# Two GIN layers of a graph network: VectorE's next sums moved between a chunk's update and its message, and one ScalarE table set for Ln and Exp

## The chip, the cores and the metric

The kernel runs on one core of one Trainium2 chip. The metric is device microseconds of one execution of the whole program; lower is better.

## What the kernel computes

The reference is a residual graph network over 100,000 nodes with 32 features and 50,000 edges sorted by target. Four graph layers follow one another, each on `relu(layernorm(x))`. The change touches the last one, a GIN (graph isomorphism network) of three layers:

```python
for l in range(NUM_LAYERS):                      # 3
    e = edge_attr @ We[l] + be[l]
    msg = jax.nn.relu(x[src] + e)
    agg = jax.ops.segment_sum(msg, dst, num_segments=n)
    h = (1.0 + EPS) * x + agg                    # EPS = 0
    x = jax.nn.leaky_relu(h @ W[l] + b[l], negative_slope=NEG_SLOPE)
...
x = x + _L3_gnn_ref(h, edge_attr_8, ...)
```

A node that is the target of no edge receives nothing in any layer: its whole way (layer norm, two root matmuls with ELU, layer norm, three 32x32 matmuls with leaky ReLU) depends on no other node. The kernel treats these nodes apart, as a plain "node network".

## The kernel before

The edges lie sorted by target in 49 chunks (`NCH`) of 128 partitions x 8 edges x 32 features. Edge stages before the GIN (`conv1_edges`, `conv2_edges`, `conv3_edges`) have the same chunks; in each, GpSimd gathers source rows with 8 indirect DMAs a chunk (`gather_from`, L954). The last layer is in `last_edges`. This case is about `gin_and_nodes` (L2437), which runs two GIN layers over the 49 chunks (`l`, `c`; `k = l*49 + c` counts on) and weaves the node network into them. Each engine has an order of its own, written out by hand, and engines meet only at semaphores. For each chunk:

- GpSimd gathers `ring` (aggregates at the source rows) up to four chunks ahead; it starts a chunk when `summed` says that the chunk four back has been read. SyncE loads `din` and `own` on the same condition.
- VectorE makes the two sums `agg = S + ring` and `own + din` (L2596, L2597) and raises `summed`.
- TensorE transposes `agg` into `psA` (L2522, waits for `summed`), ScalarE copies that to `aT` (L2553), TensorE multiplies edge attributes into `psE` (L2528) and `aT` into `psD` (L2533).
- VectorE runs `message(l, c)`: from `psD` the new source features `S` and target features `yd` (L2572 to L2577; below this half is called the update), then the message `mm = psE + S`, its ReLU into `T`, and the running segment sum (L1585, L2580, L2583, L1592; below this half is called the message). The next chunk's sums stand behind all of it.
- ScalarE copies the segment sums to rows (`flatten`, L1598), SyncE stores them and `yd`.

`NodeNet` processes its nodes in 25 rounds of two streams. A round is cut in 8 parts, and chunk c gets parts a and b (0 and 1, 2 and 3, 4 and 5, 6 and 7 in turn), so four chunks make a round. Each part is a chain TensorE, ScalarE, VectorE over both streams, and each part needs the one before it. Parts 1 and 4 invert a variance as `exp(-0.5*ln(v))`: Ln at L2371, Exp at L2374. Part a of TensorE stands between the transposes of `agg` and the `psE`, `psD` matmuls, part b behind them. On VectorE both stand behind the sums and ahead of the chunk's `message`.

Of the kernel before, what the change touches and what calls it, by code (L numbers as in the profile page):

```python
# [13 lines left out]
CH = 8  # L14
# [32 lines left out]
def over(ap, axis, n):  # L47

    ap = ap.unsqueeze(axis)
    shape = list(ap.shape)  # L50
    shape[axis] = n
    return ap.broadcast_to(shape)
# [875 lines left out]
def carry_pe(g, pe, c, base, back=False):  # L928
    F = c.F
    pe.wait_ge(c.ask, base + 1)  # L930
    pe.matmul(c.ps[0][0:F, 0:P], c.edge[:, 0, :], g.ident[:, :], start=True, stop=True)
    pe.matmul(c.ps[1][0:F, 0:P], c.edge[:, 1, :], g.ident[:, :], start=True, stop=True).then_inc(c.told, 1)
    pe.wait_ge(c.ask, base + 2)
    s = c.run[:, 1:P + 1] if back else c.run[:, 0:P]
    pe.matmul(c.ps[2][:, 0:F], s, g.ident[0:F, 0:F], start=True, stop=True).then_inc(c.told, 1)
# [14 lines left out]
def gather_from(g, pool, table, idx, ring, c, at, sem):  # L950

    for j in range(CH):
        w = c * CH + j
        pool.indirect_dma_start(out=ring[:, at + j, :], out_offset=None, in_=table,  # L954
                                in_offset=bass.IndirectOffsetOnAxis(ap=idx[:, w:w + 1], axis=0)).then_inc(sem, 16)
# [1481 lines left out]
def gin_and_nodes(g, B, rows_b, S, QB, tabs, out):  # L2437


    N2, NR, NCH = 2 * CH, 4, g.NCH  # L2440
    with Phase(g, "gin") as ph:
        lk, summed, new, turned, flat, done, used = (ph.sem(n) for n in ("lk", "summed", "new", "turned", "flat", "done", "used"))
        eturned, eflat, edone, eused = (ph.sem("ea_" + n) for n in ("turned", "flat", "done", "used"))
# [8 lines left out]
        segs = [Segments(Tag(ph, f"s{l}"), g, B, tabs[l + 1], psX) for l in range(2)]  # L2452
        net = NodeNet(Tag(ph, "n"), g, out, 2)
        parts = lambda l, c: range(2 * (l * (NCH + 1) + c), 2 * (l * (NCH + 1) + c) + 2)
# [3 lines left out]
        @block.gpsimd  # L2458
        def _(pool):
            for l in range(2):  # L2460
                for c in range(NCH):
                    k = l * NCH + c
                    if k >= NR:
                        pool.wait_ge(summed, k - NR + 1)
                    gather_from(g, pool, tabs[l], QB, ring[k % NR], c, 0, got[k % NR])
                segs[l].mend(pool)
# [41 lines left out]
        @block.tensor  # L2508
        def _(pe):
            pe.wait_ge(net.cleared, net.NS)  # L2510
            for l in range(2):
                for c in range(NCH):
                    k, cols = l * NCH + c, slice(c * CH, (c + 1) * CH)
                    a, b = parts(l, c)
                    if k:
                        pe.wait_ge(eflat, k)
                    pe.transpose(psX[0:8 * 13, 384:512], rows_b[:, cols, :].rearrange("p t f -> p (t f)"), g.ident[:, :]).then_inc(eturned, 1)
                    pe.wait_ge(summed, k + 1)
                    if k:
                        pe.wait_ge(flat, k)  # L2520
                    for q in range(4):
                        ins = pe.transpose(psA[:, q * P:(q + 1) * P], agg[k % 2][:, 4 * q:4 * q + 4, :].rearrange("p t f -> p (t f)"), g.ident[:, :])  # L2522
                    ins.then_inc(turned, 1)
                    net.tensor(pe, a)
                    pe.wait_ge(eflat, k + 1)
                    if k >= 2:
                        pe.wait_ge(eused, k - 1)
                    pe.matmul(psE[:, (k % 2) * 256:(k % 2) * 256 + 256], eT[k % 2][:, :], g.we[l + 1][:, :], start=True, stop=True).then_inc(edone, 1)  # L2528
                    pe.wait_ge(flat, k + 1)
                    if k:  # L2530
                        pe.wait_ge(used, k)
                    for q in range(4):
                        ins = pe.matmul(psD[:, q * P:(q + 1) * P], aT[k % 2][:, q * P:(q + 1) * P], g.w3[l][:, :], start=True, stop=True)  # L2533
                    ins.then_inc(done, 1)
                    net.tensor(pe, b)
                carry_pe(g, pe, segs[l].c, 0)
                for j in parts(l, NCH):
                    net.tensor(pe, j)

        @block.scalar  # L2540
        def _(act):
            for l in range(2):
                for c in range(NCH):
                    k = l * NCH + c
                    a, b = parts(l, c)
                    act.wait_ge(eturned, k + 1)
                    if k >= 2:
                        act.wait_ge(edone, k - 1)
                    act.copy(eT[k % 2][:, :], psX[0:8 * 13, 384:512]).then_inc(eflat, 1)
                    act.wait_ge(turned, k + 1)  # L2550
                    if k >= 2:
                        act.wait_ge(done, k - 1)
                    act.copy(aT[k % 2][:, :], psA[:, :]).then_inc(flat, 1)  # L2553
                    net.scalar(act, a)
                    if c:
                        segs[l].flatten(act, c - 1)
                    net.scalar(act, b)
                segs[l].flatten(act, NCH - 1)
                for j in parts(l, NCH):
                    net.scalar(act, j)  # L2560

        @block.vector
        def _(v):
            link = Link(v, lk)
            for st in net.streams:
                v.memset(st.x[:, :, :], 0.0).then_inc(net.cleared, 1)

            def message(l, c):
                k, cols, seg = l * NCH + c, slice(c * CH, (c + 1) * CH), segs[l]
                b = k % 2  # L2570
                v.wait_ge(done, k + 1)
                v.tensor_tensor(e[:, :, :], psD[:, :].rearrange("p (t f) -> p t f", f=D), over(g.gbias[:, l, :], 1, N2), ALU.add).then_inc(used, 1)  # L2572
                v.wait_ge(used, k + 1)
                link(v.scalar_tensor_tensor(S[:, cols, :], e[:, 0:CH, :], 0.01, e[:, 0:CH, :], ALU.mult, ALU.max))
                if k >= 2:
                    v.wait_ge(kept[b], 16 * (k // 2))
                v.scalar_tensor_tensor(yd[b][:, :, :], e[:, CH:N2, :], 0.01, e[:, CH:N2, :], ALU.mult, ALU.max).then_inc(new, 1)  # L2577
                seg.open(v, link, c)
                v.wait_ge(edone, k + 1)
                v.tensor_tensor(mm[:, :, :], psE[:, b * 256:b * 256 + 256].rearrange("p (t f) -> p t f", f=D), S[:, cols, :],  # L2580
                                ALU.add).then_inc(eused, 1)
                v.wait_ge(eused, k + 1)
                link.inc(v.tensor_scalar(seg.into(c), mm[:, :, :], 0.0, None, ALU.max))  # L2583
                seg.scan(v, link, c)
                v.wait_ge(new, k + 1)

            for l in range(2):
                for c in range(NCH):
                    k, cols = l * NCH + c, slice(c * CH, (c + 1) * CH)
                    if c:  # L2590
                        message(l, c - 1)
                    v.wait_ge(got[k % NR], 16 * CH * (k // NR + 1))
                    v.wait_ge(dgot[k % NR], 32 * (k // NR + 1))
                    if k >= 2:
                        v.wait_ge(turned, k - 1)
                    link.inc(v.tensor_tensor(agg[k % 2][:, 0:CH, :], S[:, cols, :], ring[k % NR][:, :, :], ALU.add))  # L2596
                    link(v.tensor_tensor(agg[k % 2][:, CH:N2, :], own[k % NR][:, :, :], din[k % NR][:, :, :], ALU.add))  # L2597
                    v.sem_inc(summed, 1)  # L2598
                    for j in parts(l, c):
                        net.vector(v, j)  # L2600
                message(l, NCH - 1)
                segs[l].close(v, link)
                for j in parts(l, NCH):
                    net.vector(v, j)
# [237 lines left out]
```

## Time and profile before

| | us |
|---|---|
| median of 3 runs (6975.15 to 6994.7) | 6987.55 |
| the profiled execution, whole | 6977.61 |
| its span | 6975.8 |
| VectorE busy | 4465.6 (64%) |
| GpSimd busy | 4446.9 (64%) |
| TensorE busy | 2345.1 (34%) |
| ScalarE busy | 1620.8 (23%) |

The shares are means over stages with different limits. `gin_and_nodes` takes the stretch from about 4795 to 6450 us, and what the change is worth must be read there. In the profile L-numbers are lines of the kernel; DVE is VectorE, ACT ScalarE, PE TensorE, POOL GpSimd. PEclk or "clock" is the granted TensorE clock as a share of 2.4 GHz.

### The profile page before, as it was taken

Reading aid. Unit: us, or ns where it says so; the run is one execution under the profiler, and the core shown is the slowest. Engines: PE = TensorE matmul, PEld = TensorE weight load, DVE = VectorE, ACT = ScalarE, POOL = GpSimd, SP = SyncE. Lnnn points to the kernel's source line nnn. Section 1 sums busy time; section 2 is a strip of 40 time slices with the busy share of each in tenths; the row PEclk is TensorE's granted clock in tenths of the full one; section 3 lists DMA queues with packets and bytes.
Section 4 is the critical chain, followed back from the end, with each engine's and each line's share of the span. In section 5 each row is a group of like instructions: output and inputs, shape, how many; then the busy total and the mean of one; then the engine's idle time right before and its main releaser. Section 6 shows DMA issues by size and latency. Waiting matters only on the chain. (4 is left out here: it accounts for less than half of the span.)

```text
span 6975.8 us, 40171 instructions
## 1 busy us (share of the span) xinstructions
PE 2345.1 (34%) x7897; PEld 1521.6 (22%) x7897; DVE 4465.6 (64%) x8496; ACT 1620.8 (23%) x2808; POOL 4446.9 (64%) x4334
## 2 busy tenths in 40 slices
PE   0000000005223300036666774333555555555322
PEld 0000000004111100024444663332233223332111
DVE  9939998995455899568886886764444444444111
ACT  0000000213011201012222333553444434443000
POOL 7777774777777187776535775776444354442777
PEclk9999999999555655566667886656777777776555
DMA  1111110111897034033322444774333332331111
GB/s 43 28 38 28 28 28 19 23 22 41 120 117 109 22 92 107 12 73 75 71 53 45 64 66 70 103 103 68 54 59 56 52 57 54 55 59 42 52 48 39
DMA packets 646156, 400.37 MB, mean 57 GB/s; under 512 B 357904, under 2 KB 603573, under 8 KB 645672
## 3 DMA queue, kind: packets, MB, share of 16 engines
q0 software_dynamic: 138304, 79.39, 16.9%
q1 hardware_dynamic: 488316, 291.24, 14.4%
q10 hardware_dynamic: 19306, 27.35, 1.1%
q14 instruction: 166, 1.35, 0.1%
q8 instruction: 64, 1.05, 0.1%
HBM read 221.09 MB, written 179.22 MB: 57 GB/s over the span
## 5 line engine op out<-in xcount | busy, mean ns | idle before, releaser
L954 POOL DMA_INDIRECT gin_ring<-tab,QB x784 | 753.0, 961 | 734.2 <-DVEq L2598 507.6
L954 POOL DMA_INDIRECT c_ring<-tab,QB x784 | 770.9, 983 | 259.5 <-issue 238.4
L1709 PE MATMUL c_psU<-spline,c_hzT 97*128 97x288 f32 x1568 | 589.8, 530 | 93.4 <-DVE c_V L1664 89.0
L1475 POOL DMA_INDIRECT nodes<-H,a_out x392 | 439.6, 1121 | 183.9 <-issue 118.2
L954 POOL DMA_INDIRECT l_ring<-in_x_dram,a_own x376 | 430.3, 1144 | 188.8 <-issue 114.3
L954 POOL DMA_INDIRECT c_ring<-a_tab,b_place x392 | 387.8, 989 | 209.2 <-issue 114.7
L954 POOL DMA_INDIRECT sort_ring<-xe_tab,b_place x392 | 433.1, 1105 | 122.7 <-issue 119.2
L954 POOL DMA_INDIRECT l_ring<-agg_tab,QA x392 | 403.6, 1030 | 140.3 <-issue 118.8
L954 POOL DMA_INDIRECT sort_ring<-in_x_dram,sort_raw x392 | 412.7, 1053 | 120.3 <-issue 119.2
L2644 POOL DMA_INDIRECT out_dram<-out_rowr,out_idxr x392 | 385.1, 982 | 145.8 <-issue 123.2
L1709 PEld LDWEIGHTS c_psU<-spline,c_hzT 97*128 97x128 f32 x1568 | 370.3, 252 | 243.8 <-ACT c_hzT L1719 80.2
L1696 PE MATMUL c_psT<-ident,c_hz 128*96 128x128 f32 x784 | 155.0, 348 | 767.8 <-DVE c_hz L1655 767.1
L1664 DVE TENSOR_TENSOR c_V<-c_psU,W 128x576 f32<-128x576 f32 x392 | 289.7, 754 | 126.4 <-PE c_psU L1709 93.7
L2407 DVE SCALAR_TENSOR_TENSOR gin_nhT<-gin_nps,gin_ninv 128x512 f32<-128x512 f32 x100 | 64.4, 686 | 429.0 <-ACT gin_ninv L2374 429.0
L2522 PE MATMUL gin_psA<-ident,gin_agg 128*128 128x128 f32 x392 | 109.2, 434 | 592.5 <-DVEq L2598 592.5
L1696 PEld LDWEIGHTS c_psT<-ident,c_hz 128*96 128x96 f32 x784 | 112.3, 160 | 822.3 <-DVE c_hz L1655 804.1
L1670 DVE TENSOR_REDUCE c_T<-c_V 128x64 f32<-128x576 f32 x392 | 283.7, 745 | 0.0
L2688 DVE TENSOR_SCALAR out_idxr<-b_out 128x8 int32 (+1 forms) x49 | 8.4, 171 | 419.8 <-DMA out_dram<-out_rowr,out_idxr 419.8
L1920 PE MATMUL c_psD<-root,c_aT 128*128 128x128 f32 x784 | 155.6, 361 | 316.3 <-ACT c_aT L1910 316.3
L1719 ACT COPY c_hzT<-c_psT 96x512 f32<-96x512 f32 x196 | 112.6, 581 | 524.2 <-PE c_psT L1696 524.1
L2430 DVE SCALAR_TENSOR_TENSOR gin_nhT<-gin_nr 128x512 f32<-128x512 f32 x150 | 104.8, 699 | 195.7 <-ACT gin_nr L2393 195.7
L1920 PEld LDWEIGHTS c_psD<-root,c_aT 128*128 128x128 f32 x784 | 140.3, 263 | 340.2 <-ACT c_aT L1910 335.3
(623 smaller groups left out, 7986.1 us busy)
## 6 DMA issues: line engine op xcount, KB each, us to landing
tab<-c_rows SPq DMA_DIRECT2D x147, 128.0 KB, 3.1
a_tab<-l1s_rows SPq DMA_DIRECT2D x49, 304.0 KB, 2.8
x_lin<-c_ring SPq DMA_DIRECT2D x49, 256.0 KB, 2.8
c_din<-dst_lin SPq DMA_DIRECT2D x98, 128.0 KB, 2.8
c_ring<-tab SPq DMA_DIRECT2D x98, 128.0 KB, 3.2
c_ring<-tab,QB POOLq DMA_INDIRECT x784, 3.6
dst_lin<-c_yd SPq DMA_DIRECT2D x98, 128.0 KB, 3.2
c_xin<-x_lin SPq DMA_DIRECT2D x98, 128.0 KB
```

The lines of the kernel that those rows point to most:

```text
L954: pool.indirect_dma_start(out=ring[:, at + j, :], out_offset=None, in_=table, in_offset=bass.IndirectOffsetOnAxis(ap=idx[:, w:w + 1], axis ...
L1475: pool.indirect_dma_start(out=g.nodes2, out_offset=bass.IndirectOffsetOnAxis(ap=A.out[:, w:w + 1], axis=0), in_=Z[:, w, :], in_offset=None ...
L1664: v.tensor_tensor(self.V[n % 3][:, :, :, :], self.psU[i % 2][:, :, 0:288].rearrange("p t (o j) -> p t o j", j=9), over(self.W01[:, at:at + ...
L1670: v.tensor_reduce(self.seg.into(c)[:, 2 * i:2 * i + 2, :], self.V[n % 3][:, :, :, :], AX.X, ALU.add).then_inc(self.added, 1)
L1696: ins = pe.transpose(self.psT[n % self.nT][0:3 * D, t * P:(t + 1) * P], self.hz[c % 2][:, 4 * u + t, :, :].rearrange("p k f -> p (k f)"), ...
L1709: ins = pe.matmul(self.psU[i % 2][:, t, 0:288], self.hzT[c % 2][:, (2 * i + t) * P:(2 * i + t + 1) * P], w[:, :, :].rearrange("p o j -> p ...
L1719: act.copy(self.hzT[c % 2][0:3 * D, u * 512:(u + 1) * 512], self.psT[n % self.nT][0:3 * D, :]).then_inc(self.flat, 1)
L1920: ins = pe.matmul(o[:, q * P:(q + 1) * P], self.aT[c % 2][:, q * P:(q + 1) * P], w[:, :], start=bias is None, stop=bias is None, skip_grou ...
L2407: v.scalar_tensor_tensor(st.hT[:, :], st.ps2[:, :], 0.0, st.inv[:, :], ALU.max, ALU.mult).then_inc(st.by_dve, 1)
L2430: v.scalar_tensor_tensor(st.hT[:, :], st.r[:, :], 0.01, st.r[:, :], ALU.mult, ALU.max).then_inc(st.by_dve, 1)
L2522: ins = pe.transpose(psA[:, q * P:(q + 1) * P], agg[k % 2][:, 4 * q:4 * q + 4, :].rearrange("p t f -> p (t f)"), g.ident[:, :])
L2644: pool.indirect_dma_start(out=out, out_offset=bass.IndirectOffsetOnAxis(ap=idxr[b][:, j:j + 1], axis=0), in_=rowr[b][:, j, :], in_offset=N ...
```

## The change

Four edits, all in `gin_and_nodes`:

1. VectorE's `message` is split in `update` and `message`. The next chunk's sums now stand between them, then part b of the chunk before, then that chunk's message, then part a of the new chunk.
2. TensorE's `psE` matmul of chunk k waits for the message of chunk k-1 (before: k-2).
3. ScalarE flattens the chunk two back instead of one back.
4. One table set with both Ln and Exp is loaded at the start of the stage.

```diff
-                    if k >= 2:
-                        pe.wait_ge(eused, k - 1)
+                    if k:
+                        pe.wait_ge(eused, k)
...
+            act.preload_act_table_set("natural_log_exp_and_others")
...
-                    if c:
-                        segs[l].flatten(act, c - 1)
+                    if c >= 2:
+                        segs[l].flatten(act, c - 2)
                     net.scalar(act, b)
+                segs[l].flatten(act, NCH - 2)
                 segs[l].flatten(act, NCH - 1)
...
-            def message(l, c):
-                k, cols, seg = l * NCH + c, slice(c * CH, (c + 1) * CH), segs[l]
+            def update(l, c):
+                k, cols = l * NCH + c, slice(c * CH, (c + 1) * CH)
...
                 v.scalar_tensor_tensor(yd[b][:, :, :], e[:, CH:N2, :], 0.01, e[:, CH:N2, :], ALU.mult, ALU.max).then_inc(new, 1)
+
+            def message(l, c):
+                k, cols, seg = l * NCH + c, slice(c * CH, (c + 1) * CH), segs[l]
+                b = k % 2
                 seg.open(v, link, c)
...
                     if c:
-                        message(l, c - 1)
+                        update(l, c - 1)
...
                     v.sem_inc(summed, 1)
-                    for j in parts(l, c):
-                        net.vector(v, j)
+                    if c:
+                        net.vector(v, parts(l, c - 1)[1])
+                        message(l, c - 1)
+                    net.vector(v, parts(l, c)[0])
+                update(l, NCH - 1)
+                net.vector(v, parts(l, NCH - 1)[1])
                 message(l, NCH - 1)
```

VectorE before, from a chunk with parts 4 and 5 to the first part of the next. `nhT<-nps,ninv` (L2407) is part 4, the two L2430 rows are part 5 and later part 6 and 7, L2572 to L2577 the update, L1585 to L1592 the message, L2596 and L2597 the next chunk's sums:

```order
L2407 SCALAR_TENSOR_TENSOR gin_nhT<-gin_nps,gin_ninv 128x512 x2
L2430 SCALAR_TENSOR_TENSOR gin_nhT<-gin_nr 128x512 x2
L2572 TENSOR_TENSOR gin_e<-gin_psD,gbias 128x512
L2574 SCALAR_TENSOR_TENSOR S<-gin_e 128x256
L2577 SCALAR_TENSOR_TENSOR gin_yd<-gin_e 128x256
L1585 COPY gin_s0T<-gin_s0T 128x32
L2580 TENSOR_TENSOR gin_mm<-gin_psE,S 128x256
L2583 TENSOR_SCALAR gin_s0T<-gin_mm 128x8x32
L1592 SCALAR_TENSOR_TENSOR gin_s0T<-b_run,gin_s0T 128x144 x2
L2596 TENSOR_TENSOR gin_agg<-S,gin_ring 128x256
L2597 TENSOR_TENSOR gin_agg<-gin_own,gin_din 128x256
L2430 SCALAR_TENSOR_TENSOR gin_nhT<-gin_nr 128x512 x4
```

The same place after the change, where the update has L2574 to L2579 and the sums L2602 and L2603:

```order
L2407 SCALAR_TENSOR_TENSOR gin_nhT<-gin_nps,gin_ninv 128x512 x2
L2574 TENSOR_TENSOR gin_e<-gin_psD,gbias 128x512
L2576 SCALAR_TENSOR_TENSOR S<-gin_e 128x256
L2579 SCALAR_TENSOR_TENSOR gin_yd<-gin_e 128x256
L2602 TENSOR_TENSOR gin_agg<-S,gin_ring 128x256
L2603 TENSOR_TENSOR gin_agg<-gin_own,gin_din 128x256
L2430 SCALAR_TENSOR_TENSOR gin_nhT<-gin_nr 128x512 x2
L1585 COPY gin_s0T<-gin_s0T 128x32
L2586 TENSOR_TENSOR gin_mm<-gin_psE,S 128x256
L2589 TENSOR_SCALAR gin_s0T<-gin_mm 128x8x32
L1592 SCALAR_TENSOR_TENSOR gin_s0T<-b_run,gin_s0T 128x144 x2
L2430 SCALAR_TENSOR_TENSOR gin_nhT<-gin_nr 128x512 x2
```

The update and the sums went ahead of part 5, and the message went behind it, ahead of part 6. No instruction was added or dropped.

ScalarE before, in the same chunk, from its copy of the transposed sums (`aT`) on: squares of part 4, Ln and Exp, `flatten`, part 5:

```order
L2553 COPY gin_aT<-gin_psA 128x512
L2366 ACTIVATE gin_ne<-gin_nps 128x512 x2
L2371 ACT_TABLE_LOAD
L2371 ACTIVATE gin_nroot<-gin_nps,eps 128x512 x2
L2374 ACT_TABLE_LOAD
L2374 ACTIVATE gin_ninv<-gin_nroot 128x512 x2
L1598 COPY gin_s0rows<-gin_s0T 128x256
L2393 ACTIVATE gin_nr<-gin_nps,bcols 128x512 x2
```

And after the change:

```order
L2554 COPY gin_aT<-gin_psA 128x512
L2366 ACTIVATE gin_ne<-gin_nps 128x512 x2
L2371 ACTIVATE gin_nroot<-gin_nps,eps 128x512 x2
L2374 ACTIVATE gin_ninv<-gin_nroot 128x512 x2
L1598 COPY gin_s0rows<-gin_s0T 128x256
L2393 ACTIVATE gin_nr<-gin_nps,bcols 128x512 x2
```

The two table loads are gone here and in every other chunk that had them; one stands at the head of the stage.

## Rows read from the trace of the kernel before

**Rows 1.** The page: busy tenths in 40 slices of the span

```profile
DVE  9939998995455899568886886764444444444111
POOL 7777774777777187776535775776444354442777
```

**Rows 2.** Stretches: length, busy PE, PEld, DVE, ACT, POOL; clock, DMA share, GB/s

```profile
3800.00:4000.00 200.00, 156.82 (x710) 120.98 (x709) 170.34 (x296) 69.59 (x119) 152.41 (x157) 0.85 0.44 64
...
4400.00:4600.00 200.00, 77.01 (x296) 64.78 (x297) 141.47 (x310) 104.61 (x156) 152.88 (x155) 0.61 0.68 102
...
4820.00:5605.00 785.00, 426.64 (x1346) 242.41 (x1344) 350.60 (x749) 336.57 (x533) 360.15 (x373) 0.74 0.33 55
```

**Rows 3.** Timeline, VectorE: sums of the first and last chunk, each layer

```profile
4810.34 0.43 DVE L2596 TENSOR_TENSOR gin_agg<-S,gin_ring 128x256 f32<-128x256 f32 x1 [13.81 <-DMA gin_ring<-tab,QB]
...
5590.61 0.40 DVE L2596 TENSOR_TENSOR gin_agg<-S,gin_ring 128x256 f32<-128x256 f32 x1
...
5634.07 0.42 DVE L2596 TENSOR_TENSOR gin_agg<-S,gin_ring 128x256 f32<-128x256 f32 x1 [6.67 <-DMA gin_ring<-tab,QB]
...
6411.96 0.40 DVE L2596 TENSOR_TENSOR gin_agg<-S,gin_ring 128x256 f32<-128x256 f32 x1
```

**Rows 4.** Who waited for whom, 4820 to 5605: total us, times, longest

```profile
PE gin_psA L2522 <- DVEq L2598: 285.2, 48, 8.0
...
POOL gin_ring L954 <- DVEq L2598: 255.1, 41, 8.2
DVE gin_nhT L2407 <- ACT gin_ninv L2374: 214.4, 25, 9.8
```

**Rows 5.** Timeline, TensorE: transposes of two chunks four apart (start, us)

```profile
5413.23 1.11 PE L2522 MATMUL gin_psA<-ident,gin_agg 128*128 128x128 f32 x4 [7.86 <-DVEq L2598]
...
5478.08 1.11 PE L2522 MATMUL gin_psA<-ident,gin_agg 128*128 128x128 f32 x4 [7.86 <-DVEq L2598]
```

**Rows 6.** Timeline of the chunk with parts 4 and 5

```profile
5430.60 3.62 PE L2324 MATMUL gin_nps<-gin_nx,center 128*128 128x512 f32 x4
...
5434.01 2.31 PE L2324 MATMUL gin_nps<-gin_ne,mean 128*128 128x512 f32 x4
...
5436.16 1.27 ACT L2371 ACTIVATE gin_nroot<-gin_nps,eps 128x512 f32<-128x512 f32 x2
...
5437.45 1.28 ACT L2374 ACT_TABLE_LOAD   x1
...
5438.74 1.15 ACT L2374 ACTIVATE gin_ninv<-gin_nroot 128x512 f32<-128x512 f32 x2
...
5440.15 1.98 PE L2324 MATMUL gin_nps<-gin_nhT,w 128*128 128x512 f32 x4 [2.50 <-DVE gin_nhT L2407]
...
5442.03 0.69 DVE L2430 SCALAR_TENSOR_TENSOR gin_nhT<-gin_nr 128x512 f32<-128x512 f32 x1 [1.34 <-ACT gin_nr L2393]
...
5443.50 0.68 DVE L2572 TENSOR_TENSOR gin_e<-gin_psD,gbias 128x512 f32<-128x512 f32 x1
...
5445.02 0.19 DVE L1585 COPY gin_s0T<-gin_s0T 128x32 f32<-128x32 f32 x1
...
5446.72 0.40 DVE L2596 TENSOR_TENSOR gin_agg<-S,gin_ring 128x256 f32<-128x256 f32 x1
...
5447.57 1.12 PE L2522 MATMUL gin_psA<-ident,gin_agg 128*128 128x128 f32 x4 [5.32 <-DVEq L2598]
```

**Rows 7.** Costliest groups: busy us, mean ns, idle before, releasers

```profile
L954 POOL DMA_INDIRECT gin_ring<-tab,QB x784 | 753.0, 961 | 734.2 <-DVEq L2598 507.6 <-issue 215.6 <-POOLq L102 9.6
...
L954 POOL DMA_INDIRECT sort_ring<-xe_tab,b_place x392 | 433.1, 1105 | 122.7 <-issue 119.2 <-DMA xe_tab<-sort_ring 3.6
```

**Rows 8.** Gathers of the two stages before: ns min/median/max

```profile
L954 POOL DMA_INDIRECT c_ring<-tab,QB x784: 940/944/1703, 3708.7 to 4762.4; - x196
```

**Rows 9.** ScalarE groups, 4780 to 6480: busy us, mean ns

```profile
L2371 ACT ACT_TABLE_LOAD x50 | 64.2, 1283 | 0.9
L2374 ACT ACT_TABLE_LOAD x50 | 64.2, 1283 | 0.9
```

## The prediction

> **What bounds the kernel now.** I read the slices of the page first: from slice 29 to 37 VectorE stands at four tenths and GpSimd at two to five [rows 1]. In that stretch, the GIN stage, no engine is full, so a chain of waits sets the pace. The table by stretches says the same: in 785 us TensorE is busy 54%, GpSimd 46%, VectorE 45%, ScalarE 43%, and DMA 33% [rows 2].
>
> The pace comes from VectorE's sums. The first and last of layer 0 stand 780.3 us apart, those of layer 1 777.9 us [rows 3], over 48 chunks each: 16.26 and 16.21, so 16.23 us per chunk. A whole round of four chunks takes 5478.08 - 5413.23 = 64.85 us [rows 5].
>
> The waits name the chain: in 48 chunks TensorE sat 285 us at the transposes of `agg` for VectorE's sums, GpSimd 255 us for the same signal, and VectorE 214 us for the inverted variance, with single waits of almost 10 us [rows 4]. One chunk shows the serial order: TensorE, ScalarE and VectorE pass the node network's parts a and b to one another; when VectorE has ended part b it does update, message and sums, while TensorE has nothing to do, and only then does TensorE begin the next chunk [rows 6].
>
> **The sums moved forward.** Update, message and sums take from 5443.50 to 5447.57, 4.07 us a chunk, and TensorE, ScalarE and the node network stand still behind them [rows 6]. Afterwards update and sums lie behind part a of VectorE, where it would wait for part b's matmuls and ScalarE; the message lies behind part b, where it would wait for the next part a. TensorE's part b needs only part a's results, which VectorE has made by then, and part a of the next chunk only part b's. So the 4.07 us go off the path: 4 x 4.07 = 16.3 us per round.
>
> Two smaller terms nearly cancel. VectorE is in order, so its 5445.02 - 5443.50 = 1.52 us of update and 5447.57 - 5446.72 = 0.85 us of sums, 2.37 us, now stand ahead of part b. In the chunk shown, VectorE waited only 1.34 us there [rows 6]: part 5 comes 1.03 us later. Parts 1 and 3 are slower chains and hide it; part 7 is built like part 5. That is some 2 us per round, an estimate from this one wait. Against it, TensorE may start the next part when the first stream of part b is through, not after both, and each stream is 0.7 us of VectorE: up to 2 us back in three of four chunks. I take zero for both together.
>
> **The added waits.** The `psE` matmul now waits for the message of the chunk before. Queued behind it on TensorE are `psE`, `psD` and part b, and VectorE's update waits for `psD`. The message is done when VectorE starts part a, whose results part b needs anyway: cost zero, and if the cover went it would be at most the message's 1.70 us (5446.72 - 5445.02). The flatten of two chunks back waits for nothing; SyncE's stores, and the loads of `din` and `own` queued behind them, are issued up to a chunk later, but these loads run four chunks ahead: zero. At the end of a layer one more flatten and store stand ahead of the close, about 1 us each; the last chunk gains some 2 to 3 us from the table loads and the earlier sums. I take -3 us for the two layer ends together.
>
> **The table loads.** A load takes 1283 ns, 100 in all [rows 9]. The second of each pair stands between Ln and Exp: Ln runs 5436.16 to 5437.43, the load 5437.45 to 5438.73, Exp starts 5438.74 [rows 6], so 1.30 us on the path. The first is partly hidden under the mean's matmul. TensorE's 3.62 us for four passes is 0.9 us a pass at the lower clock, so that matmul's first result is there between 1.2 and 2 us after 5434.01, and Ln started at 5436.16: 0.2 to 1.0 us. In part 1 psE and psD give the load more cover; I take 0.1. A round: 2 x 1.30 + 0.6 + 0.1 = 3.3 us. Alone, over 24 rounds, this is 79 us. The Trainium skill (ScalarE: Activation LUTs, What ACT_TABLE_LOAD costs) puts a switch at about 2.66 us, load and a drain; by that the 50 second loads would give 133 us instead of 65. The trace shows 0.02 us between the end of Ln and the load, and no drain of that size.
>
> **The clock.** The first matmuls of the chunk shown took 3.62 us and those of the same shape 10 us later 1.98 us [rows 6]: the granted clock was at its lower level, 1.2 GHz, behind the wait at `psA` (5.3 us here, up to 8 us [rows 4]), and at 2.4 GHz after some microseconds of work. The mean of the stretch is 0.74 [rows 2]. With the wait at `psA` gone the clock should fall less often. If it never fell, each chunk would gain 1.64 us, 6.6 us per round. If it falls as often as now, nothing.
>
> **The chain's new length.** 64.85 - 16.3 - 3.3 = 45.25 us per round with today's clock, 11.3 us per chunk; 45.25 - 6.6 = 38.65 us, 9.7 us per chunk, with the clock always up. Half way is 10.5.
>
> **The new floor.** Below that lies GpSimd. In the two stages before, it never waits: 157 gathers in 200 us, and 155 [rows 2], so 1.27 and 1.29 us each, 10.2 and 10.3 us per chunk of eight. In the GIN the row gives 753.0 + 215.6 us for 784, 9.9 us per chunk [rows 7], on quieter engines. VectorE would be busy 350.6 / 48 = 7.3 of 10.7 us, 68%, TensorE and DMA below the loads of those stages. I take 10.3 as the floor.
>
> So the pace is the larger of a floor of 10.3 and a chain of 9.7 to 11.3. The two are close; a chunk whose chain is longer than the gathers can use what GpSimd has gathered ahead, but late gathers also leave TensorE idle, which keeps the clock from staying up. I choose 10.7 us per chunk.
>
> **The sum.** 96 steps x (16.23 - 10.7) = 531 us, and 3 us at the ends. The profiled execution took 6977.6: 6977.6 - 534 = 6444. The median of the runs is 10 us above it (0.14%), so the forecast for the median is 6454 us. At the floor of 10.3 it is 6415; at 11.3, 6511.
>
> **Rivals.** *The chain stays long* (11.3 to 13 us per chunk): VectorE's in-order delays do not cancel, and the clock falls in every chunk, since parts 5 to 7 have small matmuls with gaps. For it: TensorE's share of 54% is made of short pieces. Against: every gap of over 5 us goes. Time 6511 to 6675.
>
> *Gathers slow down, mildly.* In the sort stage, where VectorE is at nine tenths or more [rows 1], a gather took 1105 ns plus 0.31 us between two [rows 7], 1.41 us: 11.3 us per chunk, 6511. Against: in the stretch at 3800, with VectorE 85% busy, the pace was still 1.27 [rows 2].
>
> *GpSimd is starved by VectorE, and the kernel gets slower.* A gather that is kept from writing its descriptors while VectorE reads two operands from SBUF would lengthen by VectorE's instructions. VectorE's share rises from 45% to 68%. It becomes slower than before only from 16.45 / 8 = 2.06 us per gather on; with each as long as the longest of the 784 in the stages before, 1.70 us [rows 8] and 0.3 between, it would be 2.0 us, 16.1 us per chunk and about 6970, and a tenth more makes 17.7 us, 7120. The median there, 0.944, speaks against it. The Trainium skill (SBUF — State Buffer, the "DVE blocks DMA" trap) says that GpSimd is locked out of the shared port pair while VectorE runs a two-port instruction, and gives about 3100 ns instead of 620 for such a DMA; by that figure a chunk would take 24.8 us and the kernel about 7800.
>
> *Only the table loads count.* If some wait that I take as covered holds the sums where they were, 79 us remain: 6908. Nothing in the order of the instructions speaks for it: the sums need only the update and gathered rows.
>
> **How the numbers follow.** Forecast (10.3 to 11.3 us per chunk, 6415 to 6511): 0.60. Long chain or slower gathers (6511 to 6675): 0.28. Under 6415, gathers at 9.9 to 10.3: 0.05. Only table loads or a middle course: 0.04. Starved GpSimd: 0.03, of which 0.01 stays within 0.3%. A measurement of this kernel can tell 0.3%, 21 us, from no change. Faster 0.97, same 0.01, slower 0.02. The range leaves out the gathers at 9.9 (6377), and above, the worst third of the long chain: 6395 to 6620.
>
> **What would show it.** In the changed kernel's trace: sums about 10.7 us apart; GpSimd's waits for `summed`, 507.6 us over both layers [rows 7], down to under 100; VectorE's wait for the inverted variance well under 9 us; no table load in the chunks; a TensorE clock above 0.8; gathers at 0.94 to 1.0 us. Wrong would be: a TensorE wait at `psE` for the message, VectorE waiting at part b behind its own sums, SyncE's loads arriving late, or gathers above 1.1 us.

## Result and profile after

| | before | after |
|---|---|---|
| median, us (8 runs each) | 6987.24 | 6431.87 |
| ratio, 95% interval | | 0.9211 [0.9201, 0.9221] |
| profiled execution, us | 6977.61 | 6430.45 |

The kernel is 7.9% faster. The forecast was 6454 us, 22 us above what was measured, and the range 6395 to 6620.

The slices of the page after show the GIN stage shorter and denser, from slice 30 on:

```profile
DVE  9929999899455579992888868867757665665111
POOL 7777777478677716777766177757767776775777
PEclk9999999999855565555666778865559998997555
```

The table by stretches, for one stretch in each layer (columns as in [rows 2]):

```profile
4820.00:5300.00 480.00, 341.86 (x1262) 193.54 (x1259) 332.21 (x705) 253.79 (x456) 368.99 (x365) 0.91 0.64 86
5340.00:5840.00 500.00, 346.28 (x1270) 195.96 (x1270) 332.01 (x702) 255.10 (x458) 380.14 (x378) 0.90 0.66 83
```

In the first stretch VectorE is busy 69% (forecast 68%), TensorE 71%, and the granted clock is 0.91 where it was 0.74 [rows 2]. The second stretch takes in 20 us between the layers, so its shares are a little lower.

VectorE's first and last sums of each layer answer to [rows 3]:

```profile
4810.87 0.42 DVE L2602 TENSOR_TENSOR gin_agg<-S,gin_ring 128x256 f32<-128x256 f32 x1 [13.69 <-DMA gin_ring<-tab,QB]
...
5316.07 0.43 DVE L2602 TENSOR_TENSOR gin_agg<-S,gin_ring 128x256 f32<-128x256 f32 x1 [1.39 <-DMA gin_ring<-tab,QB]
...
5359.84 0.42 DVE L2602 TENSOR_TENSOR gin_agg<-S,gin_ring 128x256 f32<-128x256 f32 x1 [7.28 <-DMA gin_ring<-tab,QB]
...
5867.64 0.43 DVE L2602 TENSOR_TENSOR gin_agg<-S,gin_ring 128x256 f32<-128x256 f32 x1 [0.69 <-DMA gin_ring<-tab,QB]
```

505.2 and 507.8 us for 48 steps: 10.53 and 10.58 us per chunk, where it was 16.26 and 16.21. 96 x (16.23 - 10.55) = 545 us of the span's 547.1 us lie there. The last sums of each layer now wait for the gathered rows. Between the layers nothing changed: 5359.84 - 5316.07 = 43.8 us against 43.5 [rows 3].

The costliest groups show what GpSimd did, against [rows 7]:

```profile
L954 POOL DMA_INDIRECT gin_ring<-tab,QB x784 | 791.6, 1010 | 249.4 <-issue 238.1
```

Its wait for the sums, 507.6 us before, is gone: GpSimd gathers without a pause from the first chunk of a layer to the last. (791.6 + 238.1) / 784 = 1.313 us per gather, 10.51 us per chunk of eight. That is the pace of the sums. So the gathers set the pace now, and a gather takes 1010 ns instead of 961.

The waits of the others, 4820 to 5300, answer to [rows 4]:

```profile
PE gin_psA L2522 <- DVEq L2604: 49.6, 35, 5.2
...
DVE gin_nhT L2407 <- ACT gin_ninv L2374: 59.7, 23, 5.7
```

One chunk with parts 4 and 5, as in [rows 6]:

```profile
5085.84 0.43 DVE L2602 TENSOR_TENSOR gin_agg<-S,gin_ring 128x256 f32<-128x256 f32 x1 [3.72 <-DMA gin_ring<-tab,QB]
...
5086.72 1.12 PE L2522 MATMUL gin_psA<-ident,gin_agg 128*128 128x128 f32 x4 [4.33 <-DVEq L2604]
...
5088.70 3.78 PE L2324 MATMUL gin_nps<-gin_nx,center 128*128 128x512 f32 x4 [0.87 <-DVE gin_nx L2424]
...
5095.07 1.14 ACT L2374 ACTIVATE gin_ninv<-gin_nroot 128x512 f32<-128x512 f32 x2
...
5095.80 1.29 DVE L2407 SCALAR_TENSOR_TENSOR gin_nhT<-gin_nps,gin_ninv 128x512 f32<-128x512 f32 x2 [4.63 <-ACT gin_ninv L2374]
...
5097.00 0.68 DVE L2574 TENSOR_TENSOR gin_e<-gin_psD,gbias 128x512 f32<-128x512 f32 x1
...
5097.71 0.69 ACT L2393 ACTIVATE gin_nr<-gin_nps,bcols 128x512 f32<-128x512 f32 x1 [0.95 <-PE gin_nps L2324]
...
5098.52 0.42 DVE L2602 TENSOR_TENSOR gin_agg<-S,gin_ring 128x256 f32<-128x256 f32 x1
...
5099.42 1.29 DVE L2430 SCALAR_TENSOR_TENSOR gin_nhT<-gin_nr 128x512 f32<-128x512 f32 x2
...
5100.16 1.98 PE L2324 MATMUL gin_nps<-gin_nhT,w 128*128 128x512 f32 x4
```

The reader is to see three things. Update and sums lie between part 4 (L2407) and part 5 (L2430). Part 5's input was ready at 5097.71 + 0.69 = 5098.40, and VectorE came to it at 5099.42, 1.02 us late, the in-order delay that was forecast as 1.03. And TensorE goes on with part 6 at 5100.16, 0.74 us after the first instruction of part 5; the message runs behind that. The first matmuls, 3.78 us for four passes, still run at the lower clock here. TensorE had waited 4.33 us for the sums before them, and the sums 3.72 us for this chunk's gathered rows.

### The profile page after: what moved, and what is told of

Read it like the earlier page. It is cut to its first block and busy times, and to the rows that moved or that the text cites. A ratio compares the mean times of both kernels' runs of the same rounds, so it can differ in the third digit from the quotient of the medians.

```text
span 6428.7 us, 40074 instructions
## 1 busy us (share of the span) xinstructions
PE 2228.4 (35%) x7897; PEld 1456.1 (23%) x7897; DVE 4469.1 (70%) x8496; ACT 1486.4 (23%) x2709; POOL 4488.9 (70%) x4334
## 5 line engine op out<-in xcount | busy, mean ns | idle before, releaser
L954 POOL DMA_INDIRECT gin_ring<-tab,QB x784 | 791.6, 1010 | 249.4 <-issue 238.1
L1278 DVE TENSOR_TENSOR l_x<-l_xr,H 128x256 f32<-128x256 f32 x49 | 21.0, 428 | 253.3 <-DMA l_ring<-agg_tab,QA 230.1
L287 DVE TENSOR_TENSOR sort_x<-sort_x 98x512 f32<-98x512 f32 (+1 forms) x315 | 189.3, 601 | 10.8
```

The costliest lines, as they stand in the source:

```text
L287: link(v.tensor_tensor(lo, x, y, ALU.min))
L1278: link.inc(v.tensor_tensor(x1c[:, 0:CH, :], xr[c % NR][:, 0:CH, :], H[:, cols, :], ALU.add))
```

## Experiments

Ratios are to the kernel before, timed on the same chip. The pace is (last minus first sum of a layer) / 48, for layer 0 and 1; the gather is the mean of 784 (e4: 392). e3 and e4 leave work out (the node rows; half of the gathered rows), so their outputs are not the reference's, and their times only tell what the limit is.

| run | ratio, 95% interval | pace, us | gather, ns |
|---|---|---|---|
| changed kernel | 0.9211 [0.9201, 0.9221] | 10.53, 10.58 | 1010 |
| e1 tables only | 0.9875 [0.9858, 0.9891] | 15.38, 15.37 | 993 |
| e2 order only | 0.9264 [0.9248, 0.9279] | 10.87, 10.89 | 1000 |
| e3 no network | 0.9141 [0.9126, 0.9157] | 10.23, 10.28 | 975 |
| e4 half the gathers | 0.9093 [0.9078, 0.9109] | 9.69, 9.66 | 1087 |
| e0 changed again | 0.9208 [0.9196, 0.9221] | 10.48, 10.57 | 1009 |
| e6 flatten one back | 0.9201 [0.9189, 0.9214] | 10.44, 10.52 | 1003 |
| e7 e in PSUM | 0.9204 [0.9192, 0.9217] | 10.41, 10.46 | 997 |
| e8 leaky ReLU too | 0.9187 [0.9175, 0.9200] | 10.29, 10.36 | 982 |
| e10 e8 again | 0.9202 [0.9189, 0.9215] | 10.29, 10.42 | 983 |
| e9 early close | 0.9174 [0.9162, 0.9187] | 10.32, 10.38 | 983 |

### e1: the table set alone

```diff
         def _(act):
+            act.preload_act_table_set("natural_log_exp_and_others")
             for l in range(2):
```

> The kernel before with the table set alone; the orders are untouched. Theory (serial chain of 16.2 us a chunk, from which only the load between Ln and Exp and a part of the one ahead of Ln go): 3.3 us a round of four chunks, 24.5 rounds, about 80 us faster than before: 6907. Rival (a switch costs load and drain, 2.66 us, at every one of the 100 loads): 200 us or more, under 6790. Rival (loads were hidden): 6987.

1.25% faster, 87 us (76 to 99), where 80 was expected; the pace fell from 16.23 to 15.37, 3.4 us a round where 3.3 was worked out. The chain between Ln and Exp is closed up:

```profile
5434.45 0.69 ACT L2371 ACTIVATE gin_nroot<-gin_nps,eps 128x512 f32<-128x512 f32 x1 [0.17 <-PE gin_nps L2324]
5435.04 1.14 ACT L2374 ACTIVATE gin_ninv<-gin_nroot 128x512 f32<-128x512 f32 x2
```

Both rivals are out: 87 us is neither 200 nor 0. By the rows of before, a switch between Ln and Exp costs the load's 1.28 us and 0.02 us beside it, and this run shows that it was on the path.

### e2: the new order alone

```diff
         def _(act):
-            act.preload_act_table_set("natural_log_exp_and_others")
             for l in range(2):
```

> The changed kernel without the table set: 100 table loads are back. Theory A (GpSimd's gathers set the pace, 10.5 us a chunk, and the node network's chain is shorter than that): most of the 80 us is hidden, 6432 to 6465. Theory B (the network's chain sets the pace and the gathers only keep step): each round is 3.3 us longer, about 6510. In between if both are close: 6465 to 6490.

The new order alone gives 0.9264. The table set adds 0.0053 to that, 37 us, against 87 us by itself: in between, as expected where both limits are close. The trace says which limit it is: the pace of the sums, 10.88, is slower than that of the gathers, (783.8 + 237.5) / 784 x 8 = 10.42. GpSimd runs ahead within its ring of four chunks and VectorE hardly waits for it:

```profile
L954 POOL DMA_INDIRECT gin_ring<-tab,QB x784 | 783.8, 1000 | 249.4 <-issue 237.5 <-POOLq L102 9.6 <-DMA tab<-gin_s0ends,b_put 1.4
...
L2601 DVE TENSOR_TENSOR gin_agg<-S,gin_ring 128x256 f32<-128x256 f32 x98 | 41.0, 418 | 20.7 <-DMA gin_ring<-tab,QB 20.7
```

In the changed kernel this idle time is 86.2 us, of which 86.1 for the gathered rows:

```profile
L2602 DVE TENSOR_TENSOR gin_agg<-S,gin_ring 128x256 f32<-128x256 f32 x98 | 41.3, 421 | 86.2 <-DMA gin_ring<-tab,QB 86.1
```

With the loads the chain is the limit, without them GpSimd. So the loads are worth only what lies between 10.88 and the gathers' pace of 10.51. The chain of 10.88 is 0.3 to 0.4 us longer than e4's 9.68 (below) with e1's 0.86 a chunk added; what makes up that rest was not separated.

### e3: without the node network

```diff
     def vector(self, v, j):
+        return
         k, part, T, A, V = self.place(j)
...
                 carry_pe(g, pe, segs[l].c, 0)
+                pe.wait_ge(segs[l].fixed, 1)
```

The same `return` stands in the network's SyncE, TensorE and ScalarE parts, and its first loads and last waits are gone.

> The changed kernel with the node network left out (the rows of nodes without incoming edges are not computed or written); TensorE, ScalarE and VectorE keep only the edge work, and TensorE waits once more at the end of a layer. Theory A (gathers set the pace, and they are lengthened by VectorE's instructions with two operands in SBUF): pace falls from 10.5 to the bare 1.25 us a gather, 10.0 us a chunk, gathers at 0.95 to 0.97 us mean, about 6370. Theory B (the network's chain sets the pace and GpSimd would be faster by itself): well under 6370, pace below 9.9.

Every one of the 98 sums now waits for gathered rows, 392.9 us in all, and the pace is the gathers': 10.23 and 10.28.

```profile
L2602 DVE TENSOR_TENSOR gin_agg<-S,gin_ring 128x256 f32<-128x256 f32 x98 | 41.7, 426 | 392.9 <-DMA gin_ring<-tab,QB 392.9
```

GpSimd alone, beside the edge work, needs 10.25 us. The network costs the changed kernel only 0.3 us a chunk, and it does so by making the gathers longer (975 to 1010 ns), 8 x 0.035 = 0.28 us. The expectation had the time (6373.5 us, about 6370 expected) but not the pace (10.25, 10.0 expected), so the time was luck: only 96 x 0.3 = 29 us of the 58 us gained come from the pace. Most of the rest lies at the layer ends, where no network part is left: the stretch between the layers fell from 43.8 to 29.1 us, and the one from the last sums to the end of the program from 561.0 to 551.4.

### e4: half the gathers

```diff
-                    gather_from(g, pool, tabs[l], QB, ring[k % NR], c, 0, got[k % NR])
+                    for j in range(4):
+                        w = c * CH + j
+                        pool.indirect_dma_start(out=ring[k % NR][:, j, :], out_offset=None, in_=tabs[l],
+                                                in_offset=bass.IndirectOffsetOnAxis(ap=QB[:, w:w + 1], axis=0)).then_inc(got[k % NR], 16)
...
-                    v.wait_ge(got[k % NR], 16 * CH * (k // NR + 1))
+                    v.wait_ge(got[k % NR], 16 * 4 * (k // NR + 1))
```

> The changed kernel with only 4 of 8 gathers a chunk in the two layers (the other half of the ring holds zeros, so the output is not the reference's). GpSimd then needs about 5.3 us a chunk and cannot set the pace. What is left is the chain of network and VectorE. Theory A: the chain is 9.7 us a chunk when the clock stays up, so about 80 us faster than the changed kernel, 6350. Theory B: the chain is the 10.6 us that the changed kernel shows, no change, 6430.

The other four rows of each chunk in the ring are set to zero once (not shown in the diff). With the gathers out of the way the chain runs at 9.69 and 9.66 us per chunk, and 9.7 was worked out from the rows before for a clock that stays up. It is at 0.92:

```profile
4820.00:5300.00 480.00, 358.32 (x1337) 200.03 (x1336) 344.40 (x749) 268.42 (x481) 195.10 (x178) 0.92 0.35 83
```

```profile
POOL gin_ring L2467 <- DVEq L2609: 183.7, 42, 7.2
```

The last 32 us of that stretch lie behind the layer's last sums; up to 5260 the clock is 0.94. GpSimd waits for VectorE again (183.7 us in that stretch), so the roles are swapped. Theory B falls. The time is 82 us under the changed kernel's: (10.55 - 9.68) x 96 = 84.

### e6: flatten one chunk back

```diff
-                    if c >= 2:
-                        segs[l].flatten(act, c - 2)
+                    if c:
+                        segs[l].flatten(act, c - 1)
...
-                segs[l].flatten(act, NCH - 2)
```

> The changed kernel with ScalarE's flatten again one chunk back instead of two. ScalarE then waits at it for the message that VectorE makes after part b and ahead of part a; it is done about when part a's last activation is. Theory A (the gathers set the pace, the chain has 0.9 us a chunk to spare): no change within 0.2%. Rival (ScalarE waits there and part b's activations behind it come later by more than that): 0.3 to 1% slower, 20 to 65 us.

No change that these runs can tell, 0.9201 against 0.9208 for e0 on the same chip, which had this expectation and met it:

> The changed kernel itself, timed beside the three that follow. Both theories: 0.921 of the kernel before, sums 10.5 to 10.6 us apart.

Within what these runs tell, edit 3 of the change neither helps nor costs.

### e7 and e8: what lengthens the gathers

I set each of the 784 gathers beside the VectorE instruction that was running when the gather began. These rows show GpSimd:

```profile
5096.86 0.94 POOL L954 DMA_INDIRECT gin_ring<-tab,QB  x1 [0.30 <-issue]
...
5101.86 1.16 POOL L954 DMA_INDIRECT gin_ring<-tab,QB  x1 [0.30 <-issue]
5103.33 1.29 POOL L954 DMA_INDIRECT gin_ring<-tab,QB  x1 [0.30 <-issue]
5104.93 0.94 POOL L954 DMA_INDIRECT gin_ring<-tab,QB  x1 [0.30 <-issue]
...
5108.68 1.47 POOL L954 DMA_INDIRECT gin_ring<-tab,QB  x1 [0.30 <-issue]
```

And VectorE beside it:

```profile
5101.81 0.81 DVE L1592 TENSOR_TENSOR_SCAN gin_s0T<-b_run,gin_s0T 128x144 f32<-128x144 f32 x2
5102.54 1.27 DVE L2430 SCALAR_TENSOR_TENSOR gin_nhT<-gin_nr 128x512 f32<-128x512 f32 x2
...
5108.04 1.29 DVE L2430 SCALAR_TENSOR_TENSOR gin_nhT<-gin_nr 128x512 f32<-128x512 f32 x2
5109.25 1.28 DVE L2434 TENSOR_TENSOR gin_nhT<-gin_nhT,gin_nx 128x512 f32<-128x512 f32 x2
```

The gather of 1.29 us began inside the first pair of L2430, which ends at 5102.54 + 1.27 = 5103.81, and ended 0.81 us after that. The one of 1.47 us began inside the second pair, which ends at 5109.33, and ended 0.82 us after that. The gather at 5096.86 began inside L2407 (5095.80 to 5097.09 in the chunk above), which reads one operand from PSUM, and took the bare 0.94 us. Over both layers, by what VectorE was in when the gather began (each cell: gathers, and how many of them took over 1.0 us):

| run | all inputs in SBUF | one input in PSUM | no instruction |
|---|---|---|---|
| before | 131, 54 | 19, 0 | 634, 0 |
| e1 | 155, 141 | 46, 0 | 583, 0 |
| changed kernel | 391, 232 | 128, 0 | 265, 0 |
| e7 | 349, 192 | 173, 0 | 262, 0 |
| e8 | 275, 166 | 250, 0 | 259, 0 |
| e4 | 247, 200 | 62, 0 | 83, 0 |

In these runs every long gather stands in the first column. In the changed kernel 231 of its 232 long gathers ended 0.70 to 0.83 us behind an instruction that was running when they began. The 159 of the first column that stayed short began within 0.05 us of the instruction's start (the one at 5104.93 is such a case) or less than 0.2 us ahead of its end. The first column holds instructions with two inputs in SBUF and also TENSOR_SCALAR with one (L2422, L2589).

That is still a coincidence in time; e7 and e8 change the cause. e7, in parts 2 and 3:

```diff
-                act.activation(st.e[:, :], st.ps[:, :], ACT.Exp, bias=g.bcols[:, i:i + 1]).then_inc(st.by_act, 1)
+                act.activation(st.ps2[:, :], st.ps[:, :], ACT.Exp, bias=g.bcols[:, i:i + 1]).then_inc(st.by_act, 1)
...
-                v.scalar_tensor_tensor(st.hT[:, :], st.e[:, :], 1.0, st.r[:, :], ALU.min, ALU.add).then_inc(st.by_dve, 1)
+                v.scalar_tensor_tensor(st.hT[:, :], st.ps2[:, :], 1.0, st.r[:, :], ALU.min, ALU.add).then_inc(st.by_dve, 1)
```

> The changed kernel, with ScalarE writing the exponentials of parts 2 and 3 into PSUM, so that 100 of VectorE's instructions read one SBUF operand instead of two. Nothing else moves. Theory (a gather is lengthened by VectorE's instructions with two SBUF operands; these make up about a sixth of that lengthening): mean gather from 1010 to about 995 ns, 0.1 us a chunk, about 10 us (0.15%) faster. Rival (the lengthening comes from DMA traffic or from VectorE's load as such): gathers stay at 1010 ns and the time within 0.1%.

e8, further (`small` is 0.01 times the biases):

```diff
-                act.activation(st.r[:, :], st.ps[:, :], ACT.Identity, bias=g.bcols[:, 2 + l:3 + l]).then_inc(st.by_act, 1)
+                act.activation(st.r[:, :], st.ps[:, :], ACT.Identity, bias=self.small[:, 2 + l:3 + l], scale=0.01).then_inc(st.by_act, 1)
...
-                v.scalar_tensor_tensor(st.hT[:, :], st.r[:, :], 0.01, st.r[:, :], ALU.mult, ALU.max).then_inc(st.by_dve, 1)
+                v.scalar_tensor_tensor(st.hT[:, :], st.ps[:, :], self.g.bcols[:, part - 3:part - 2], st.r[:, :], ALU.add, ALU.max).then_inc(st.by_dve, 1)
```

> As the one before, and the leaky ReLU of parts 5 to 7 reads its larger operand from PSUM (bias added by VectorE, ScalarE writes 0.01 x), so that 250 of VectorE's instructions in the network read one SBUF operand instead of two. Theory: the mean gather goes to 970 to 980 ns (975 without any network), pace 10.3 us a chunk, 25 us (0.4%) faster than the changed kernel, about 0.9175 of the kernel before. Rival (load or traffic): no change.

The mean gather fell from 1009 to 997 and 982 ns; these are the rows of e7 and e8:

```profile
L954 POOL DMA_INDIRECT gin_ring<-tab,QB x784 | 781.3, 997 | 249.4 <-issue 238.4 <-POOLq L102 9.6 <-DMA tab<-gin_s0ends,b_put 1.4
```

```profile
L954 POOL DMA_INDIRECT gin_ring<-tab,QB x784 | 770.0, 982 | 249.4 <-issue 238.4 <-POOLq L102 9.6 <-DMA tab<-gin_s0ends,b_put 1.4
```

VectorE is as busy as before (340.63 us of 480 in e8, 333.88 in e0), DMA carries the same bytes, and what was changed is where VectorE reads its operands. The gathers that begin well inside one of the changed instructions (0.05 us or more behind its start, 0.13 us or more ahead of its end) settle it. Inside L2418 (parts 2 and 3) with two inputs in SBUF 32 of 32 were long, with one in PSUM (e7) 0 of 32, while at L2430 (parts 5 to 7), unchanged in e7, 40 of 48 were (39 of 42 in the changed kernel). With L2430's input moved as well (e8) 0 of 57 were long. So the place of the operands is the cause, and neither load nor traffic.

The mean moves for smaller reasons too: e6, which touches no operand, had 1003 ns. The 12 ns of e7 would therefore say little alone; the 27 ns of e8 came again in e9 and e10. In time e7 shows nothing (1.4 us under e0 on the same chip, 10 expected). The pace of e8 fell with the gathers to 10.29 and 10.36, and all five of its runs lie under all five of e0 on the same chip; the medians are 12 us apart, half of what was expected. But e10 measured 0.9202 for the same kernel, and 43.1 us between the layers where 41 was expected:

> e8 once more, beside e9: 0.9187 of the kernel before, pace 10.3 us a chunk, 41 us between the layers.

So the gathers' part is shown; the 0.1 to 0.2% in time is at the edge of what the runs tell.

### e9: e8 with an earlier close of each layer

e8, flatten one back, and at the end of a layer:

```diff
                 update(l, NCH - 1)
-                net.vector(v, parts(l, NCH - 1)[1])
                 message(l, NCH - 1)
+                net.vector(v, parts(l, NCH - 1)[1])
```

with the last flatten ahead of ScalarE's part b.

> A version meant to beat the changed kernel: the PSUM operands of e8, flatten one chunk back as in e6, and at the end of each layer the last chunk's message ahead of its part b on VectorE, with its flatten ahead of part b on ScalarE. Theory: pace 10.3 us a chunk from the gathers; the stretch between the last sums of layer 0 and the first of layer 1, 43.4 us in the changed kernel, falls by 2 to 5 us, at both layer ends: 5 to 10 us below e8, about 0.1% to 0.15%. Rival (that stretch is set by the stores of the segment sums, not by the message): no change against e8.

0.9174 [0.9162, 0.9187] is clear of the changed kernel's 0.9208 and 0.9211, and the lowest ratio of a kernel that does all the work. That it beats e8 is not shown: e8's interval [0.9175, 0.9200] overlaps it, its runs (6398.5 to 6416.2 us) overlap those of e10 beside it (6408.1 to 6440.2), and the profiled execution of e9 was 8 us longer than that of e10. The stretch between the layers was 39.3 us, where the same e8 kernel had 41.2 and 43.1; from the last sums of the second layer to the end nothing moved (562.3 us, and 562.4 and 562.8). So the close was 2 to 4 us shorter at one layer end, where 2 to 5 at both was expected, and the rival, no change, is not ruled out.

## Why the prediction was right, and which of its steps missed

- **What bounds it** (the serial chain, 16.23 us a chunk): right. GpSimd, which waited for the sums in a third of the stretch before (255 of 785 us), is the limit after.
- **The sums off the path, and the two small terms that cancel**: right in their sum, not shown term by term. e4 measures the chain alone at 9.68 us; 9.66 (38.65 / 4) was the sum with the clock always up. It was not always up: 61 of 200 passes of the node network's first matmul (`center`) still took 1.0 us or more in e4, 123 before. So part of the agreement to 0.02 us is luck. The delay that was priced came out to 0.01 us in the chunk shown. In the mean of e4's 25 rounds VectorE comes 1.00 us late to part 5 and 0.85 us late to part 7, 1.9 us a round where some 2 was forecast; 0.33 us at part 6, behind the message, had been taken as covered. What TensorE's earlier start gives back was not measured by itself.
- **Table loads**: 3.3 us a round forecast, 3.4 in e1. Both together are worth less than the two apart: beside the new order the loads are worth 37 us, not 87, since the gathers' pace lies beneath. The Trainium skill (ScalarE: Activation LUTs, What ACT_TABLE_LOAD costs) counts 2.66 us for a switch; by that, as an estimate, the 50 second loads alone are 133 us, more than the 99 that e1's interval allows for all 100.
- **The clock**: the answer was "between never and as often as now", and the middle was taken. The mean is 0.91, near the upper end, but of the same 200 passes 77 were slow in the changed kernel, where 123 were before. The chain as a whole was mis-sized: it was put at 10.5 where e4 has 9.7. How much of that is the clock was not measured by itself.
- **The floor**: 10.3 us was taken from the two stages before; it is 10.51. The step "GpSimd 10.3" missed the lengthening of the gathers by the network's instructions, 0.28 us a chunk (e3); their mean is 1.010 us, just above the 0.94 to 1.0 that was forecast. The milder rival, slower gathers, came true at a fifth of its price (10.3 to 10.5 instead of 11.3), but not by VectorE's load, to which it tied them.
- **The choice of 10.7**: the larger of a chain of 10.5 and a floor of 10.3 with 0.2 for their mixing. It is 10.55 for another reason: a floor of 10.5 above a chain of 9.7. The two misses nearly cancel. Of the 22 us, 96 x 0.15 = 14 are this.
- **The rest of the 22 us**: the profiled execution lies 1.4 us under the median of its kernel, and not 10 us as was carried over from three runs before: 9 us. The layer ends gave 2 us, not 3.
- **Added waits at nothing**: right. TensorE never waits for `eused` at L2528 (its idle time there is all issue, 47.9 us), and e6 shows the flatten's place to be free. The wait for one message back instead of two was not tried by itself. The Trainium skill (PSUM — Partial Sum Buffer, PSUM bank collisions raise a hardware error) says that TensorE must not write a bank while VectorE reads it; the two halves of `psE` share one bank, the stage's eight PSUM tiles leave none free, and no run here shows what the wait would save.
- **GpSimd starved**: the rule of the Trainium skill (SBUF — State Buffer, the "DVE blocks DMA" trap) points at a real effect. Its size here is 0.94 us lengthened to 1.47 at most and to 1.01 in the mean, not 0.62 to 3.1. The rival had the mechanism, operands in SBUF, but charged it too much: a gather is held only for the rest of what VectorE is in when the gather begins, not for every such instruction. The same page says that an instruction of VectorE with two SBUF inputs takes the shared pair against a GpSimd instruction that reads SBUF. The gather reads its offsets `QB` there, and e7 and e8 agree.

## What to carry to other kernels

When a serial chain is broken up, ask which engine runs next without a pause, and what it costs when the others are dense: here the floor under the chain was worth knowing within 0.2 us, since it decided what every other edit was still worth. Two edits on one path do not add up once a second limit lies between them: 87 us alone, 37 together. Where GpSimd's gathers are the limit, look at which VectorE instruction each gather begins in; letting that instruction read one operand from PSUM took the lengthening away here, though it was worth only 0.1 to 0.2% of the time.

## What was not expected of the hardware

With half the gathers (e4) a gather took 1087 ns in the mean, more than with all of them, though VectorE was little busier (323 against 305 us of the 440 from 4820 on). There GpSimd waits for VectorE's sums and starts its gathers as VectorE goes on, and so 247 of 392 began inside an instruction with all inputs in SBUF, 200 of which were long. In the changed kernel it was 391 of 784, and 232 long. In e1 too the mean rose, from 961 to 993 ns, with the order of VectorE unchanged: 155 gathers began inside such an instruction instead of 131, but further inside, and 141 were long instead of 54. So not VectorE's load counts but what it is in at the moment when a gather begins. Four gathers, two in e9 and two in e10, took over 1.0 us although they began inside an instruction with an input in PSUM; why is open.
